# Delta tail: a PSUM bank per head, query scale in the output norm, identity products behind semaphores

## The diff under test

The outputs of the scan move from two banks (5 and 6) to four (0 to 3), one for each head. `earlier` runs chunk by chunk with the heads inside, and waits once for `within` instead of before each head. The query's scale r is no longer multiplied in: o·r·rsqrt(mean(o²)·r² + eps) is computed as o·rsqrt(mean(o²) + eps·v), where v = 1/r² is at hand. The identity products are 8, 7 and 5 instead of 30, the second part behind norm y's shift and the third behind norm d's variance. In the last norm VectorE does tiles 2 and 3 first, and their store goes first.

```diff
-    VALUES, XT, COL, MIX, KQ, GRAM, UW, STATE, OUT = 0, 6, 6, 7, 4, 2, 4, 7, 5
+    VALUES, XT, COL, MIX, KQ, GRAM, UW, STATE, OUT = 0, 6, 6, 7, 4, 2, 4, 7, 0
-    WARM_X, WARM_T, WARM_D = 9, 72, 30
+    WARM_X, WARM_T, WARM_D = 9, 72, (8, 7, 5)
-    outputs = lambda: ps[:, OUT:OUT + 2, 0:HALF].rearrange("p two (m c) -> p m two c", c=32)
+    outputs = lambda: ps[:, OUT:OUT + H2, 0:P].rearrange("p h (t c) -> p t h c", c=32)
+    by_tile = lambda a: a.rearrange("p (t h) c -> p t h c", h=H2)
...
             sp.wait_ge(s.out_done, 2)
+            sp.dma_start(out[:, 2:4, :], x[:, 2:4, :]).then_inc(m.stored, 16)
+            sp.wait_ge(s.out_done, 4)
             sp.dma_start(out[:, 0:2, :], x[:, 0:2, :]).then_inc(m.stored, 16)
-            sp.wait_ge(s.out_done, 4)
-            sp.dma_start(out[:, 2:4, :], x[:, 2:4, :]).then_inc(m.stored, 16)
...
             def within(t):
-                for e in range(4 * t, 4 * t + 4):
-                    at = 32 * (e // 2)
+                for head in range(H2):
                     for c in range(4):
-                        last = pe.matmul(ps[rows(c), OUT + e % 2, at:at + 32], qk_att[rows(c), 1, t, 1, rows(e % 4)],
-                                         uw[rows(c), e, 0, :], start=e < 2, stop=False, tile_position=(32 * c, 32 * c),
-                                         skip_group_check=True)
+                        last = pe.matmul(ps[rows(c), OUT + head, rows(t)], qk_att[rows(c), 1, t, 1, rows(head)],
+                                         uw[rows(c), H2 * t + head, 0, :], start=t == 0, stop=False,
+                                         tile_position=(32 * c, 32 * c), skip_group_check=True)
...
             def earlier(t):
                 pe.wait_ge(s.stepped, min(4 * t + 2, NCH - 2))
-                for head in range(H2):
-                    u = H2 * t + head
-                    pe.wait_ge(s.o_rows, max(u, 1))
-                    for n in range(4 * t, 4 * t + 4):
-                        c, at = n % 4, 32 * (2 * t + head // 2)
-                        if n:
-                            before = N[:, 0, :] if n == 1 else state[:, n, :]
-                            last = pe.matmul(ps[rows(c), OUT + head % 2, at:at + 32], mq[rows(head), n, 1, :],
-                                             before[rows(head), :], start=False, stop=True,
-                                             tile_position=(32 * head, 32 * c), skip_group_check=True)
+                if t == 0:
+                    pe.wait_ge(s.o_rows, 1)
+                for n in range(max(4 * t, 1), 4 * t + 4):
+                    for head in range(H2):
+                        before = N[:, 0, :] if n == 1 else state[:, n, :]
+                        last = pe.matmul(ps[rows(n % 4), OUT + head, rows(t)], mq[rows(head), n, 1, :],
+                                         before[rows(head), :], start=False, stop=True,
+                                         tile_position=(32 * head, 32 * (n % 4)), skip_group_check=True)
+                if t == NT - 1:
                     last.then_inc(s.o_rows, 1)
...
-            keep_warm(m, pe, ON, WARM_D)
+            keep_warm(m, pe, ON, WARM_D[0])
+            pe.wait_ge(s.y_stat, 1)
+            keep_warm(m, pe, ON, WARM_D[1])
+            pe.wait_ge(norm_d.var_done, 1)
+            keep_warm(m, pe, ON, WARM_D[2])
             turn(dn, s.dn_ready, DT, s.d_turned)
...
-            up(chain, dve.tensor_copy(rq[:], r[:, :, 0, :]))
+            up(chain, dve.tensor_scalar(eps_q[:], vb[:, 0:32].rearrange("p (t j h) -> p t j h", t=NT, j=2)[:, :, 0, :],
+                                        1e-5, None, ALU.mult))
...
-            up(chain, dve.scalar_tensor_tensor(out=rq2[:], in0=r[:, :, 0, :], scalar=1.0 / HD2, in1=r[:, :, 0, :],
-                                               op0=ALU.mult, op1=ALU.mult))
...
-            link(dve, chain, dve.tensor_tensor(o_sum[:], o_sum[:], by_e(rq2[:]), ALU.mult))
-            link(dve, chain, dve.tensor_scalar(o_sum[:], o_sum[:], 1e-5, None, ALU.add))
+            link(dve, chain, dve.scalar_tensor_tensor(out=o_sum[:], in0=o_sum[:], scalar=1.0 / HD2, in1=by_e(eps_q[:]),
+                                                      op0=ALU.mult, op1=ALU.add))
             rsqrt_steps(dve, chain, o_sum[:], r_o[:], t_o[:])
-            link(dve, chain, dve.tensor_tensor(ro[:], r_o[:], by_e(rq[:]), ALU.mult))
...
             norm_z.of(dve, chain, lambda t: ps[:, DOWN[t], 0:P], s.y_stat, ready=(s.downs, 1))
-            for t in range(2):
-                dve.wait_ge(s.normal, t + 3)
-                dve.tensor_tensor(x[:, t, :], x[:, t, :], z[:, t, :], ALU.add).then_inc(s.out_done, 1)
             normalise(norm_z, lambda t: ps[:, DOWN[t], 0:P], z, s.z_done, range(2, NT))
             for t in range(2, NT):
                 dve.wait_ge(s.z_done, t - 1)
+                dve.tensor_tensor(x[:, t, :], x[:, t, :], z[:, t, :], ALU.add).then_inc(s.out_done, 1)
+            for t in range(2):
+                dve.wait_ge(s.normal, t + 3)
                 dve.tensor_tensor(x[:, t, :], x[:, t, :], z[:, t, :], ALU.add).then_inc(s.out_done, 1)
```

More of the change, by code:

```diff
@@ L1352, in delta_block @@
     vb, rb, tb = (sb(n, [P, 36]) for n in ("vb", "rb", "tb"))
-    by_v, by_k, rq, rq2, f_scale = (sb(n, [P, NT, H2]) for n in ("by_v", "by_k", "rq", "rq2", "f_scale"))
+    by_v, by_k, eps_q, f_scale = (sb(n, [P, NT, H2]) for n in ("by_v", "by_k", "eps_q", "f_scale"))
     kq, mq = sb("kq", [P, NCH, 2, 32]), sb("mq", [P, NCH, 2, 32])
@@ L1360, in delta_block @@
     osq, on, onT = sb("osq", [P, G, 32]), sb("on", [P, G, 32]), sb("onT", [P, S])
-    o_sum, r_o, t_o, ro = (sb(n, [P, G]) for n in ("o_sum", "r_o", "t_o", "ro"))
+    o_sum, r_o, t_o = (sb(n, [P, G]) for n in ("o_sum", "r_o", "t_o"))
     dT, gt, h = sb("dT", [P, S]), sb("gt", [P, HCH3, S]), sb("h", [P, HCH3, S])
@@ L1663, in _ @@
                 copy_uw(t)
-            act.wait_ge(s.o_rows, NT * H2 + 1)
-            act.activation(by_two(osq[:]), outputs(), ACT.Square).then_inc(s.o_squared, 1)
+            act.wait_ge(s.o_rows, 2)
+            act.activation(by_tile(osq[:]), outputs(), ACT.Square).then_inc(s.o_squared, 1)
             act.wait_ge(s.on_turned, 1)
@@ L1844, in _ @@
             link(dve, chain, dve.tensor_reduce(o_sum[:], osq[:], AX.X, ALU.add))
-            link(dve, chain, dve.tensor_tensor(o_sum[:], o_sum[:], by_e(rq2[:]), ALU.mult))
-            link(dve, chain, dve.tensor_scalar(o_sum[:], o_sum[:], 1e-5, None, ALU.add))
+            link(dve, chain, dve.scalar_tensor_tensor(out=o_sum[:], in0=o_sum[:], scalar=1.0 / HD2, in1=by_e(eps_q[:]),
+                                                      op0=ALU.mult, op1=ALU.add))
             rsqrt_steps(dve, chain, o_sum[:], r_o[:], t_o[:])
-            link(dve, chain, dve.tensor_tensor(ro[:], r_o[:], by_e(rq[:]), ALU.mult))
-            dve.tensor_tensor(by_two(on[:]), outputs(),
-                              ro[:].rearrange("p (m two) -> p m two", two=2).unsqueeze(3).to_broadcast([P, G // 2, 2, 32]),
+            dve.tensor_tensor(by_tile(on[:]), outputs(),
+                              r_o[:].rearrange("p (t h) -> p t h", h=H2).unsqueeze(3).to_broadcast([P, NT, H2, 32]),
                               ALU.mult).then_inc(s.on_done, 1)
```

## What the kernel has to compute

```python
# delta rule: H = 4 heads of 32, chunks of 32 tokens
q = l2norm(q); k = l2norm(k)          # x * rsqrt(sum(x*x) + 1e-6)
def step(S, xs):
    qi, ki, ui, wi, g = xs
    attn = qi @ swapaxes(ki) * tril_inc
    u_t = ui - wi @ S
    o_i = qi @ S + attn @ u_t
    S_new = g * S + einsum('bhck,bhcv->bhkv', ki, u_t)
    return (S_new, o_i)
...
o = rmsnorm(o, o_norm_w)              # x * rsqrt(mean(x*x) + 1e-5) * w
core = o.reshape(b, l, H * dv) @ Wo
return core + gate * frac
# feed-forward
h = silu(gate) * up
return einsum('bsh,dh->bsd', h, wd)
```

## The kernel as it stood

| | us |
|---|---|
| time, median of 3 (lowest, highest) | 348.06 (346.36, 348.55) |
| the profiled execution's own time | 346.84 |
| its span on the slowest core (cores 340.2 to 345.0) | 345.0 |
| `earlier` products in the chain of waits | 305.8 to 310.4 |
| output norm, from the squares to `on` | 310.4 to 314.8 |
| norms y and d and the sum into x | 318.7 to 326.8 |
| feed-forward's turn and products | 327.3 to 338.3 |
| last norm, sum and store | 338.3 to 345.0 |
| granted clock of TensorE, 302.3 to 320 / 321 to 341 | 0.50 / 0.81 |

### Its profile

How to read it: one execution, slowest core, us unless ns; L and a number is a source line. 1 busy time by engine, 2 the same in 40 slices (tenths; PEclk the granted TensorE clock), 3 DMA queues, 4 the chain that set the end, 5 groups by cost and what they waited for, 6 DMA issues and landing times. The chain is left out here.

```text
span 345.0 us, 7402 instructions; the slowest of 8 cores (340.2 to 345.0 us)
## 1 busy us (share of the span) xinstructions
PE 296.2 (86%) x2920; PEld 229.8 (67%) x2920; DVE 210.7 (61%) x599; ACT 142.2 (41%) x281; POOL 95.6 (28%) x141
## 2 busy tenths in 40 slices
PE   5999999998688778799998777999799999974992
PEld 5766676674454566794845665967588998853941
DVE  4397776610669975446388964546787995315623
ACT  2887766664334584423253864221344200001120
POOL 6712756570135560010034640101140500000201
PEclk9999999999998778588888868888885888555786
DMA  4865750000004000000022000000000000000001
GB/s 113 231 204 159 184 192 2 0 3 2 1 0 108 0 3 1 2 2 0 0 57 53 2 1 2 2 0 0 2 0 3 3 0 3 6 4 0 2 0 30
DMA packets 11010, 11.86 MB, mean 34 GB/s; under 512 B 4832, under 2 KB 7776, under 8 KB 10976
## 3 DMA queue, kind: packets, MB, share of 16 engines
q1 hardware_dynamic: 10688, 11.13, 11.9%
q10 hardware_dynamic: 288, 0.26, 0.2%
HBM read 8.77 MB, written 0.26 MB: 26 GB/s over the span
## 5 line engine op out<-in xcount | busy, mean ns | idle before, releaser
L190 PE MATMUL ps<-ident 128*128 128x128 f32 x372 | 55.5, 316 | 9.1 <-DMA ident<-in_ident 4.1
L190 PEld LDWEIGHTS ps<-ident 128*128 128x128 f32 x372 | 53.4, 229 | 10.3 <-issue 5.7
L618 DVE TENSOR_REDUCE a_negm<-ps 128x2 f32<-128x1024 f32 x32 | 38.0, 1221 | 14.0 <-PE ps L323 13.6
L504 ACT ACTIVATE a_prob<-ps 128x512 f32<-128x512 f32 x64 | 34.1, 605 | 9.2 <-PE ps L345 9.1
L345 PE MATMUL ps<-a_qx,a_kz 128*128 128x256 f32 x128 | 25.5, 306 | 2.0 <-ACT a_prob L504 1.5
L1013 ACT ACTIVATE b_prob<-ps,b_low_scaled,b_root 128x128 f32<-128x128 f32 x64 | 23.2, 479 | 6.4 <-DVE b_low_scaled L1139 6.4
L345 PEld LDWEIGHTS ps<-a_qx,a_kz 128*128 128x128 f32 x128 | 19.8, 189 | 6.9 <-ACT a_prob L504 4.1
L1075 POOL TENSOR_TENSOR b_rot<-b_rot,b_swap 128x1024 f32<-128x1024 f32 x8 | 18.9, 2359 | 17.5 <-DVE b_swap L1120 17.5
L323 PE MATMUL ps<-a_kz,a_qg 128*128 128x512 f32 x64 | 22.0, 426 | 0.5 <-DVE a_kz L648 0.4
L351 PE MATMUL ps<-a_prob,a_va 128*32 128x256 f32 x256 | 17.9, 385 | 0.0
L783 PE MATMUL ps<-b_wqkv,b_h_in 128*128 128x512 f32 x32 | 17.4, 684 | 0.0
(11 more groups left out here) (359 smaller groups left out, 648.0 us busy)
## 6 DMA issues: line engine op xcount, KB each, us to landing
b_past<-b_v SPq DMA_DIRECT2D x14, 128.0 KB, 2.4
b_wqkv<-in_b_wqkv SPq DMA_DIRECT2D x2, 768.0 KB, 7.7
c_w_taps<-in_c_taps SPq DMA_DIRECT2D x1, 768.0 KB, 5.3
b_w<-in_b_w SPq DMA_DIRECT2D x2, 341.0 KB, 8.4
b_wo<-in_b_wo SPq DMA_DIRECT2D x2, 256.0 KB, 8.3
b_direct<-in_b_direct SPq DMA_DIRECT2D x2, 256.0 KB, 4.5
b_swap<-in_b_swap SPq DMA_DIRECT2D x2, 256.0 KB, 4.7
a_kz<-a_kg SPq DMA_DIRECT2D x8, 64.0 KB, 2.0
```

The costliest lines, as they stand in the source:

```text
L190: pe.matmul(m.ps[:, bank, at:at + P], m.ident[:], m.ident[:], start=True, stop=True)
L504: act.activation(prob[:, q % 3, j, :], ps[:, EX + exp_item(e) % 3, :], ACT.Exp).then_inc(s.act_served, 1)
L618: dve.tensor_reduce(negm[:, g, qt, j:j + 2], ps[:, bank:bank + 2, :], AX.X, ALU.max, negate=True).then_inc(s.dve_served, 1)
```

## Forecast, written ahead of the run

The prediction took one chain through the delta tail to set the end, every removed piece on it counting in full. Four terms, 1.8, 0.4, 1.0 and 0.5 us, summed to 3.7 us, giving 344.3 us, range 342.4 to 346.4.

## Measured

New time over old: 0.990, so faster.

| | before | after |
|---|---|---|
| time, median of 8 runs each, us | 347.78 (345.47 to 348.55) | 343.56 (343.05 to 345.06) |
| ratio after / before, 95% interval | | 0.990 (0.9867 to 0.9934) |
| span of the slowest core in the profile, us | 345.0 | 341.2 |

The kernel is 1% faster; the interval allows 2.3 to 4.6 us of the 347.78. To see where they came from, I read each stretch on all 8 cores of each profile, from the end of one named instruction to the start or end of the next, and took the median of the cores (us).

What follows compares the result with a forecast made beforehand.

Steps and rivals of the forecast that it cites:

- the bank per head: In the `earlier` products: without a wait per head only the passes' pace is left, 4.58 us becoming 2.8, gain 1.8 us.
- the pause inside the stretch: In the `earlier` products: TensorE's pause of 0.58 us, which the prediction said may stay.
- The query scale in the output norm: In the output norm: two small VectorE steps, 0.21 us each with the link, leave the chain, gain 0.4 us.
- The copies ahead of the elimination: Query-scale copies ahead of the elimination: they were hidden, so removing them gives nothing.
- The identity products: Ahead of the turned tiles: three parts behind semaphores end by 325.9 us, turned tiles come at about 327.0, gain 1.0 us.
- The strongest way to the other side: Feed-forward: pauses between identity parts keep the clock at 0.50, products grow about 6 us, kernel 350.4 us; chance 5 in 100.
- The last norm: In the last norm: VectorE no longer waits for ScalarE's first tile, last addition ends near 342.2 us, gain 0.5 us.

## Looking back

### Why the prediction was right

The prediction was 344.3 us, from a sum of 3.7 us. Measured were 343.56 us, 4.2 us below the 347.78 of before, a ratio of 0.990 (0.9867 to 0.9934). The main cause is that work left the chain that sets the end, in four places, 3.2 us together by the stretches of the traces. The largest is the bank per head: with two banks and their waits put back alone, the stretch of the `earlier` products went from 3.18 to 4.38 us. The whole times beside it, 344.28 us in five runs and 343.05 in one run of a four-bank version, spread too much to add to that.

- **The bank per head: 1.8 us forecast, 1.2 to 1.4 found.** The mechanism held: a wait ahead of each head set the pace, 0.45 us for a pair of heads, of which the weight loads stood still for about 0.2. With four banks the passes run at 14 ns, in the old order of the loops as in the new. The term was too large, because the pause inside the stretch, 0.58 us on the slowest core before, was named as one that may stay, and it grew instead, to 1.32 us. The pause comes with TensorE's supply of instructions: 127 or 128 passes lie between one pause and the next, in 3.3 to 4.5 us. With 72 passes taken out of the stream ahead of the scan, it moved from ahead of the last 76 passes of this stretch to ahead of its last 4. Faster products wait longer for it, which gave back about 0.7 us. The Trainium skill, page "TensorEngine Tiling (Array Packing)", section "Restrictions and Gotchas", says that different row tiles must not use one PSUM bank at the same time and that software has to see to it; by that the waits could only go with the banks. No run here took the waits away in two banks, so none shows that they were needed there.
- **The query scale in the output norm: 0.4 forecast, 0.41 found.** Two steps of 0.18 us with their links left the chain on every core. The copies ahead of the elimination were hidden, as forecast: their part of VectorE's work took 0.42 us on every core of both kernels.
- **The identity products: 1.0 forecast, 0.85 found,** in the median of the cores. The forecast had the last turned tile 0.2 us behind norm d's last tile; it came 0.4 us behind. The gain hangs on the granted clock: at 0.81 the 30 products ended up to 2.1 us behind norm d's root and held the turned tiles back; with 30 products at once but a clock of 1.00, the stretch took 1.53 us, as with 20; so what 30 cost at 0.81 was read from the kernel before, not tried. The semaphores hold something of their own: with 20 products in one block the clock fell to 0.50 on five of eight cores, behind idle pieces of 1.40 to 2.37 us, and stayed up on the three whose pieces were 0.45 to 0.92. The feed-forward of those five took 1.1 to 2.7 us longer than cores at the same clock without a fall take (10.31 us at 0.81, 8.61 at 1.00). The strongest way to the other side, a clock that falls through the pauses, thus exists, but on no core of the changed kernel did it come, and in that run its price was 1.1 to 2.7 us and not the 6 forecast, since the clock rose again within the feed-forward.
- **The last norm: 0.5 forecast, 0.6 found.** With the old order alone put back, the stretch to the last addition took 2.40 instead of 1.64 us, and the end behind it 0.15 us less.

The four terms add up to 3.7 us in the forecast and 3.2 in the stretches. The measured 4.2 us lie above both, inside an interval of 2.3 to 4.6. The profiles put a further 1.4 us in front of the scan, where one hidden VectorE step went, and 0.4 us the other way inside it. In front it is VectorE's wait for the products of the keys, longer by 1.0 us on six of eight cores before and on two after, and a later start of the first product of the scan, 0.79 us behind the inverse before and 0.20 after. Why these differ stays open; no term of the forecast had them, and that the whole time fell by more than the sum, though the first term was too large, is luck. Measured at another time, the kernel before took 346.38 us (7 runs) and a four-bank version with the old order of loops 343.05 (one run), 3.3 us less, near the sum of the stretches.

### What to carry to other kernels

A wait between groups of tiny products sets their pace (16 passes in 0.45 us with it, 76 in 1.04 without); if it only guards a PSUM bank, spread the outputs over more banks. But count the instructions as well: in a long run of 32x32 products, here where 127 passes came every 3.3 to 4.5 us (26 to 36 ns a pass), the instruction supply takes over, and part of the time saved between the products comes back as a pause. Products that only hold the clock up belong behind semaphores, so that they neither overrun the work that follows nor leave it a long idle stretch.

### What the runs showed of the hardware

- TensorE's instruction stream stalled after a fixed number of instructions: 127 or 128 passes of load and product lay between one stall and the next, in 3.3 to 4.5 us. In the `earlier` products it stood ahead of the last 76 passes, on all 40 cores of the five four-bank kernels with the 72 identity products in front of the scan, for 0.8 to 1.9 us (14 ns a pass), and on 14 of the 16 cores of the two two-bank kernels, for 0.2 to 0.9 us (28 ns a pass). Fewer instructions ahead only move it: with 36 wide identity products in place of the 72 it stood ahead of the last 4 passes on all 8 cores, for 2.0 to 2.5 us, and the scan and the `earlier` products took 2.4 us more.
- With a block of 20 identity products and nothing behind it, the granted clock fell to 0.50 on the five cores whose idle piece ahead of the turns was 1.40, 1.40, 1.57, 1.77 and 2.37 us, and stayed up on the three with 0.45, 0.63 and 0.92 us. With the same 20 products in three parts, the idle pieces were at most 1.02 us and it stayed up on all 8 cores.
- Two banks did not slow the 32x32 products themselves: inside a group of 16 the weight loads took 0.25 to 0.29 us, against 0.90 us for 75 with four banks; the 0.18 to 0.24 us behind each group, where a semaphore is waited for, made the pace.
